# Storing the first layer's weighted one-hots in DRAM and loading them in the third layer's messages

### What is the reference?

```python
# layer 0: neighbour sum
h = jnp.einsum('nf,ef->ne', x, weight)
msgs = vals[:, None] * h[col]
out = jax.ops.segment_sum(msgs, row, num_segments=N_NODES)
...
# layer 2: messages of scalars and vectors, weighted with a filter W of each edge
W = (h @ Wf2 + bf2) * rcut_ij[:, None]
m_s = s2 * W[:, :2 * F]
m_v = (v2.reshape(e, 2 * F, 3) * W[:, 2 * F:4 * F, None]).reshape(e, 6 * F)
...
agg = jax.ops.segment_sum(x_ij, idx_i, num_segments=n)
...
x = x + _L0_gnn_ref(_layernorm(x, axis=-1), L0_gnn_weight, src, dst, edge_weight)
...
x = x + _L2_gnn_ref(_layernorm(x, axis=-1), src, dst, edge_attr_20, edge_weight, edge_attr_3, ...)
```

### What was edited?

`aggregate` gets an argument `keep`, which layer 0 gives: SyncE stores each four one-hots (256 KB) in a DRAM tensor `hots`, and VectorE waits for the store before it writes a one-hot buffer again. VectorE's loop over the chunks is unrolled in all three uses of `aggregate`. `vector_messages` loads four one-hots behind each block of filters, on the same queue and semaphore, and its one-hot instruction is gone. Declarations of tiles and semaphores are left out below.

```diff
@@ def aggregate @@
-        hot = [s.sb(f"hot{j}", [P, P]) for j in range(DEEP)]
+        hots = s.sb("hots", [P, DEEP, P])
+        hot = [hots[:, j, :] for j in range(DEEP)]
...
+            if keep is not None:
+                @block.sync
+                def _(sp):
+                    for b in range(CH // QUAD):
+                        j = b % (DEEP // QUAD)
+                        sp.wait_ge(marked, QUAD * (b + 1))
+                        sp.dma_start(keep[:, b * QUAD:(b + 1) * QUAD, :], hots[:, j * QUAD:(j + 1) * QUAD, :])\
+                            .then_inc(kept[j], 16)
+                    for sem in kept:
+                        sp.wait_ge(sem, 16 * (CH // DEEP))
...
-                def one_hot(chunk, j):
+                def one_hot(chunk):
+                    j = chunk % DEEP
                     dve.wait_ge(summed, chunk + 1)
-                    low = rec[:, bass.ds(chunk, 1), lo:lo + 1].rearrange("p a b -> p (a b)")
+                    if keep is not None and chunk >= DEEP:
+                        dve.wait_ge(kept[chunk // QUAD % (DEEP // QUAD)], 16 * (chunk // DEEP))
+                    low = rec[:, chunk, lo:lo + 1]
...
                 for j in range(LEAD):
-                    one_hot(j, j)
-                with dve.Fori(0, LOOPS - 1) as i:
-                    for j in range(DEEP):
-                        if j % KNOWN == 0:
-                            tiles = tiles_of(nc, c, dve, order, i * DEEP + j)
-                        one_hot(i * DEEP + j + LEAD, (j + LEAD) % DEEP)
-                        add(i * DEEP + j, j, tiles)
...
+                    one_hot(j)
+                for chunk in range(CH):
+                    if chunk % KNOWN == 0:
+                        tiles = tiles_of(nc, c, dve, order, chunk)
                     if chunk + LEAD < CH:
-                        one_hot(chunk + LEAD, (j + LEAD) % DEEP)
...
+                        one_hot(chunk + LEAD)
+                    add(chunk, tiles)
@@ def vector_messages @@
-        hot = [s.sb(f"hot{j}", [P, P]) for j in range(MADE)]
+        hot = [s.sb(f"hot{b}", [P, QUAD, P]) for b in range(BLOCKS)]
...
-            engine.wait_ge(filed[q // QUAD % BLOCKS], 16 * (q // QUAD // BLOCKS + 1))
+            engine.wait_ge(filed[q // QUAD % BLOCKS], 32 * (q // QUAD // BLOCKS + 1))
...
+                    sp.dma_start(hot[b % BLOCKS][:], c.hots[:, b * QUAD:(b + 1) * QUAD, :])\
+                        .then_inc(filed[b % BLOCKS], 16)
...
-                    pe.wait_ge(marked, q + 1)
+                    wait_filter(pe, q)
...
-                def one_hot(q):
-                    dve.tensor_scalar(hot[q % MADE][:], c.iota[:, 0:P], c.rec_s[:, q, S_LO:S_LO + 1],
-                                      c.rec_s[:, q, S_W:S_W + 1], ALU.is_equal, ALU.mult).then_inc(marked, 1)
...
                         dve.tensor_tensor(d[:, 0, :], d[:, 0, :], d[:, 1, :], ALU.add).then_inc(halved, 1)
-                        one_hot(q)
                         dve.wait_ge(halved, q + 1)
                         dve.tensor_tensor(d[:, 0, :], d[:, 0, :], d[:, 2, :], ALU.add).then_inc(dotted, 1)
```

More of the change, by code:

```diff
@@ L161, in __init__ @@
         self.rows = dram("rows", [4 * N, D])
+        self.hots = dram("hots", [P, CH, P])
         self.slot = sb("slot", [P, 2, EP], I32)
@@ L822, in tiles_of, with aggregate @@
     return tiles
-def aggregate(nc, c, tag, order, rec, index, lo, weight, table, total, clear=False, ahead=None, dense=None):
+def aggregate(nc, c, tag, order, rec, index, lo, weight, table, total, clear=False, ahead=None, dense=None, keep=None):
     with Stage(nc, tag) as s:
@@ L838, in aggregate @@
         loaded = s.sem("loaded")
+        kept = [s.sem(f"kept{b}") for b in range(DEEP // QUAD)] if keep is not None else []
         flat = total[:, :, :].rearrange("p t d -> p (t d)")
@@ L878, in one_hot @@
                     if weight is None:
-                        dve.tensor_scalar(hot[j][:], c.iota[:, 0:P], low, None, ALU.is_equal).then_inc(marked, 1)
+                        dve.tensor_scalar(hot[j], c.iota[:, 0:P], low, None, ALU.is_equal).then_inc(marked, 1)
                     else:
-                        w = rec[:, bass.ds(chunk, 1), weight:weight + 1].rearrange("p a b -> p (a b)")
-                        dve.tensor_scalar(hot[j][:], c.iota[:, 0:P], low, w,
+                        dve.tensor_scalar(hot[j], c.iota[:, 0:P], low, rec[:, chunk, weight:weight + 1],
@@ L883, in one_hot, with add @@
                                           ALU.is_equal, ALU.mult).then_inc(marked, 1)
-                def add(chunk, j, tiles):
-                    tile = tiles[j % KNOWN]
+                def add(chunk, tiles):
                     dve.wait_ge(summed, DEEP + chunk + 1)
                     dve.wait_ge(added, LEAD + chunk)
-                    there = flat[:, bass.ds(tile * D, D)]
-                    dve.tensor_tensor(there, there, part[j % LEAD][:], ALU.add).then_inc(added, 1)
+                    there = flat[:, bass.ds(tiles[chunk % KNOWN] * D, D)]
+                    dve.tensor_tensor(there, there, part[chunk % LEAD][:], ALU.add).then_inc(added, 1)
@@ L892, in _ @@
                 for j in range(LEAD):
-                    one_hot(j, j)
-                with dve.Fori(0, LOOPS - 1) as i:
-                    for j in range(DEEP):
-                        if j % KNOWN == 0:
-                            tiles = tiles_of(nc, c, dve, order, i * DEEP + j)
-                        one_hot(i * DEEP + j + LEAD, (j + LEAD) % DEEP)
-                        add(i * DEEP + j, j, tiles)
-                for j in range(DEEP):
-                    chunk = (LOOPS - 1) * DEEP + j
+                    one_hot(j)
@@ L902, in _ @@
+                for chunk in range(CH):
+                    if chunk % KNOWN == 0:
+                        tiles = tiles_of(nc, c, dve, order, chunk)
                     if chunk + LEAD < CH:
-                        one_hot(chunk + LEAD, (j + LEAD) % DEEP)
-                    if j % KNOWN == 0:
-                        tiles = tiles_of(nc, c, dve, order, chunk)
-                    add(chunk, j, tiles)
+                        one_hot(chunk + LEAD)
+                    add(chunk, tiles)
             @block.tensor
@@ L924, in sums @@
                         pe.wait_ge(landed[j][0], landed[j][1] + (i + 1) * 16)
-                        pe.matmul(part[j % LEAD][:], hot[j][:], rows[j][:], start=True, stop=True)\
+                        pe.matmul(part[j % LEAD][:], hot[j], rows[j][:], start=True, stop=True)\
                             .then_inc(summed, 1)
@@ L1758, in vector_messages @@
         filed = [s.sem(f"filed{b}") for b in range(BLOCKS)]
-        placed, begun, mixed, marked, halved, dotted, outer, scaled, vectored, summed, added, loaded = (s.sem(n) for n in (
-            "placed", "begun", "mixed", "marked", "halved", "dotted", "outer", "scaled", "vectored", "summed", "added",
+        placed, begun, mixed, halved, dotted, outer, scaled, vectored, summed, added, loaded = (s.sem(n) for n in (
+            "placed", "begun", "mixed", "halved", "dotted", "outer", "scaled", "vectored", "summed", "added",
             "loaded"))
@@ L1851, in _ @@
                     pe.wait_ge(outer, q + 1)
-                    pe.matmul(part[k][:, 0:D], hot[k][:], mess[k][:, P:P + D], start=True, stop=True)
-                    pe.matmul(part[k][:, D:2 * D], hot[k][:], mess[k][:, P + D:P + 2 * D], start=True, stop=True)\
+                    pe.matmul(part[k][:, 0:D], hot[q // QUAD % BLOCKS][:, q % QUAD, :], mess[k][:, P:P + D], start=True, stop=True)
+                    pe.matmul(part[k][:, D:2 * D], hot[q // QUAD % BLOCKS][:, q % QUAD, :], mess[k][:, P + D:P + 2 * D], start=True, stop=True)\
                         .then_inc(summed, 1)
@@ L1990, in layer0_messages @@
         prepare(nc, c, a, w0)
-    aggregate(nc, c, "l0a", 0, c.rec_s, S_OTHER, S_LO, S_W, c.rows[0:N, :], c.X)
+    aggregate(nc, c, "l0a", 0, c.rec_s, S_OTHER, S_LO, S_W, c.rows[0:N, :], c.X, keep=c.hots)
 def layer0_memory(nc, c, a):
```

### What did one profiled run look like?

How to read it: one execution, slowest core, us unless ns; L and a number is a source line. 1 busy time by engine, 2 the same in 40 slices (tenths; PEclk the granted TensorE clock), 3 DMA queues, 4 the chain that set the end, 5 groups by cost and what they waited for, 6 DMA issues and landing times. The chain is left out here.

```text
span 2664.0 us, 23922 instructions
## 1 busy us (share of the span) xinstructions
PE 2085.1 (78%) x5190; PEld 893.5 (34%) x5190; DVE 1739.4 (65%) x4493; ACT 656.2 (25%) x1801; POOL 1561.3 (59%) x1563
## 2 busy tenths in 40 slices
PE   6986887678878788777989849485788777588975
PEld 3442223234334344333433224243222224133232
DVE  7765774388888878762156850625999992456853
ACT  3530001122222222220000011004777774010000
POOL 5775776477777777765667720003888870047720
PEclk9998999889989998998999979778999998799987
DMA  5556664099999999994267710004666640057711
GB/s 192 210 209 165 209 211 128 25 403 407 405 406 399 406 392 410 399 385 140 80 199 210 203 44 0 8 17 160 222 219 219 205 161 17 0 176 209 209 40 51
DMA packets 184319, 542.87 MB, mean 204 GB/s; under 512 B 47132, under 2 KB 49648, under 8 KB 179392
## 3 DMA queue, kind: packets, MB, share of 16 engines
q0 software_dynamic: 136080, 459.45, 48.2%
q1 hardware_dynamic: 48128, 82.20, 9.5%
HBM read 485.86 MB, written 55.69 MB: 203 GB/s over the span
## 5 line engine op out<-in xcount | busy, mean ns | idle before, releaser
L1559 POOL DMA_INDIRECT m_rows<-in_L_ffn_w_rows,m_memory x512 | 508.4, 993 | 183.2 <-issue 111.3
L1531 PE MATMUL m_out<-m_rows,m_diag 128*128 128x512 f32 x1024 | 495.9, 637 | 131.1 <-ACT m_diag L1497 131.0
L1653 DVE SCALAR_TENSOR_TENSOR m_rows<-XL,m_rows 128x512 f32<-128x512 f32 x512 | 335.1, 689 | 91.9 <-DMA m_rows<-in_L_ffn_w_rows,m_memory 90.3
L1531 PEld LDWEIGHTS m_out<-m_rows,m_diag 128*128 128x128 f32 x1024 | 199.8, 202 | 387.4 <-issue 223.5
L1497 ACT ACTIVATE m_diag<-ident,m_value 128x128 f32<-128x128 f32 x512 | 163.6, 390 | 500.7 <-DVE m_value L1659 500.7
L1852 PE MATMUL t_part<-t_mess,t_hot 128*128 128x512 f32 x288 | 159.5, 635 | 85.6 <-DVE t_mess L1897 68.5
L925 PE MATMUL l0a_part<-l0a_rows,l0a_hot 128*128 128x512 f32 x288 | 155.3, 636 | 47.8 <-DMA l0a_rows<-rows,l0a_at 42.0
L1791 POOL DMA_INDIRECT t_rows<-rows,t_at x144 | 164.8, 1145 | 29.9 <-issue 20.7
L1878 DVE TENSOR_TENSOR tg_total<-tg_total,t_part 128x1024 f32 x144 | 174.2, 1210 | 10.1 <-issue 7.0
L642 POOL DMA_INDIRECT by_dst<-loose_d,slot x136 | 133.0, 978 | 76.8 <-issue 40.2
L339 POOL DMA_INDIRECT by_src<-pre_ring,slot x136 | 134.6, 990 | 59.1 <-issue 39.9
(11 more groups left out here) (394 smaller groups left out, 3062.9 us busy)
## 6 DMA issues: line engine op xcount, KB each, us to landing
t_fil<-by_src SPq DMA_DIRECT2D x36, 1040.0 KB, 5.7
m_rows<-in_L_ffn_w_rows,m_memory POOLq DMA_INDIRECT x512, 6.1
rows<-l1t_row SPq DMA_DIRECT2D x32, 256.0 KB, 2.0
l1w_w<-in_L_gnn_W_rel SPq DMA_DIRECT2D x4, 1024.0 KB
l1h_w<-in_L_gnn_W_ffn SPq DMA_DIRECT2D x2, 2048.0 KB, 7.4
l0a_rows<-rows,l0a_at POOLq DMA_INDIRECT x144, 3.6
l1a_rows<-rows,l1a_at POOLq DMA_INDIRECT x144, 3.7
t_rows<-rows,t_at POOLq DMA_INDIRECT x144, 3.9
```

The lines of the kernel that those rows point to most:

```text
L1531: pe.matmul(out[u][:], diag[slot][:], rows[slot][:, D:2 * D], start=h == 0 and k == 0, stop=h == HEADS - 1 and k == TOPK - 1).then_inc(use ...
L1559: pool.indirect_dma_start(rows[slot][:], None, a["L0_ffn_w_rows"], bass.IndirectOffsetOnAxis(ap=memory[T % 2][:, h * TOPK + k:h * TOPK + k ...
L1653: last = dve.scalar_tensor_tensor(out=rows[first + k][:, 0:D], in0=c.XL[:, T, :], scalar=1.0, in1=rows[first + k][:, 0:D], op0=ALU.mult, o ...
```

### What were the times without the change?

| what | value |
|---|---|
| time, median of 3 | 2669.69 us |
| the profiled execution: time, span | 2665.76 us, 2664.0 us |
| busy share of the span: PE, DVE, ACT, POOL | 78%, 65%, 25%, 59% |
| one-hots of l0a, first and last start | 242.3 and 421.5 us |
| gathers of layer 2's messages, first and last start | 1832.7 and 2177.9 us |
| adds of layer 2's messages (144), first and last start | 1848.4 and 2197.0 us |
| from 1950 to 2050 us: busy PE, DVE, ACT, POOL | 80.37, 97.96, 76.64, 89.12 us |
| the same stretch: TensorE's granted clock, DMA share, rate | 1.00, 0.64, 214 GB/s |
| from 246 to 428 us (l0a): busy PE, DVE, POOL; DMA share, rate | 154.77, 139.44, 134.04 us; 0.69, 206 GB/s |

### Faster or slower?

The edit hardly moved the run time (-0.17%).

The changed kernel takes 2665.19 us, the median of 15 runs (2661.58 to 2668.82), against 2669.63 us of the kernel before, also of 15 runs (2665.23 to 2673.03). The ratio is 0.9983, with a 95% interval from 0.9975 to 0.9991: 4.4 us less (2.4 to 6.7 by the interval), where 20 us were forecast. The profiled execution spans 2664.1 us, as long as the one of before (2664.0), so the two traces are compared by stage and not by span. What hides the gain in the spans lies between layer 0's sums and layer 1's: from the last gather of the one to the first of the other the trace of before took 921.8 us and this one 926.0 us.

A forecast was written before the change was run, and what follows sets the result against it. The prediction took VectorE to bound layer 2's messages and GpSimd's gathers to pace layer 0's sums. Its sum was 2669.7 - 21.6 for the one-hot + 2 for later start and stores = 2650 us, range 2641 to 2663 us.

The forecast's parts named there:

- VectorE binds, as it runs without idle time: Layer 2's messages: VectorE sets the steady pace, adds included; 348.5 us between first and last of 144 adds, 2.44 a chunk.
- The two dot adds move from 0.46 to 0.31 us apart: Layer 2's messages: without the one-hot between them, the dependent adds gain 0.15 us a chunk, 144 x 0.15 = 21.6 us.
- GpSimd's own round is near 2.2 us and fits under VectorE's new 2.29 us: Layer 2's messages: gather, product and about 0.16 us issue leave room, so the gain stays on the path, if barely.
- 1 us for a later start of the messages: Layer 2's messages: 64 KB a chunk more loaded with the filter, eight chunks ahead; a cost of 1 us.
- 1 us for the stores in layer 0: Layer 0's sums: stores of 64 KB a chunk on another queue, behind a ring of 16; 1 us of cost.
- Unrolling VectorE's loop in the sums gives about nothing: All three sums: VectorE isn't the bound there, so unrolling its loop gains about nothing.
- The rival, that the stores slow layer 0 by 29 us: Layer 0's sums: stores delay gathered rows, chunk 1.45 us and not 1.25, ending at 2679 us; chance of slower 0.05.

### Why was the prediction wrong?

The forecast was 2650 us (2641 to 2663), a gain of 20 us; 2665.19 us were measured. Its direction was right, but the small gain came from the few rounds in which GpSimd isn't the limit, not from the steady ones it was worked out for.

**The main cause.** In layer 2's messages GpSimd's own round sets the pace: 0.16 us issue, 1.19 us gather (0.21 us of it a wait for VectorE's product of filter and rows), 0.02 us between and 1.01 us product, 2.38 us a chunk before and after. Taking the one-hot from VectorE shortened VectorE's own round from 2.33 to 2.20 us, and VectorE spent the difference waiting at the next instruction that reads two SBUF operands while GpSimd's product reads SBUF: the product of dots and filter took 0.47 us where it had taken 0.33. With a third of GpSimd's product left out in both kernels, the same change was worth 18.0 us (2662.88 to 2644.88 us); with the whole product, 4.4 us.

**VectorE binds, as it runs without idle time.** Wrong, and it was the reading of the profile that misled: an instruction that is held up by the other engine's product counts as busy, so no idle time doesn't yet mean that the engine sets the pace. VectorE was 97.96 us busy in 100 and was yet held up 0.05 us in each round (0.33 against 0.28 us for the same instruction where no gathers run).

**The two dot adds move from 0.46 to 0.31 us apart, a gain of 0.15 us a chunk.** Right for VectorE alone: 0.32 us apart after, and a round shorter by 0.13 us.

**GpSimd's own round is near 2.2 us and fits under VectorE's new 2.29 us.** This is the step that failed: GpSimd's round is 2.38 us. The gather's 0.99 us in that sum came from the start of the stage, where VectorE's product was nearly over as the gather began. In the steady round the gather begins while VectorE's product of filter and rows (0.41 us) runs, waits for it, and takes 1.19 us. With that product left out, the median gather took 981 ns and the kernel 2646.74 us, where the changed kernel took 2665.19 us. Both engines restart when GpSimd's product ends (in both kernels VectorE's held instruction ends 0.16 us after it, and the gather starts 0.16 us after it), so the same overlap comes back in every steady round, and taking out the one-hot didn't change it. The 2.29 us was off as well: it is the mean distance of the adds, 2.44 us, less 0.15, and that mean holds the long rounds around the loads of tile numbers; the steady round was 2.38 us, and VectorE's own 2.33 us became 2.20 us. So even with a gather of 0.98 us the two engines would have been only 0.03 us apart.

The Trainium skill's page "SBUF — State Buffer", section "Who interferes with whom", tells of a probe in which VectorE's `tensor_tensor` did not stall DMAs issued by GpSimd. Here the measurement decides: the gather's record goes from 0.98 to 1.19 us beside such an instruction.

**1 us for a later start of the messages and 1 us for the stores in layer 0.** Both about nothing. First gather to first add took 15.8 us before and 15.1 after; layer 0's gathers span 179.1 us, and 179.2 before; with the loads of the one-hots taken away but for the first three blocks the kernel took 2664.33 us, as the changed kernel with its 2665.19 us. The rival, that the stores slow layer 0 by 29 us, didn't come.

**Unrolling VectorE's loop in the sums gives about nothing.** Right: layer 1's gathers span 182.5 us (182.7 before), layer 3's 182.7 (182.9).

**Where the 4.4 us come from.** VectorE's shorter round shows only where GpSimd's round isn't the limit: the six chunks after the last gather, 6 x 0.13 = 0.8 us, and the rounds around the loads of tile numbers every eighth chunk, where GpSimd waits for VectorE. Eight chunks, gather to gather around such loads, take 19.43 us before (1889.49 to 1908.92) and 19.29 us after (1891.05 to 1910.34): 17 times 0.14 is 2.4 us. With the 0.7 us at the start this makes 3.9 us, by estimate the whole of the stage's gain in the traces.

### What carries over to other kernels?

When two engines of a stage are both nearly full, add up each one's round from the steady part of the stage and compare the sum with the period, to the hundredth: here GpSimd's 2.38 us was the period, and its gather had to be read there and not at the start. Compare an instruction's duration with that of the same instruction where its neighbour is silent; what it takes longer is a wait that no idle time shows. Work taken from VectorE pays only as far as GpSimd's round. Where both read SBUF, look at which instructions of the two engines overlap: here the gather's wait of 0.21 us was more than the 0.13 us of the one-hot. Whether another order of the instructions wins it back wasn't tried.

### What did the runs show of the hardware?

- VectorE's products with both operands in SBUF stood still for the whole of a GpSimd product: 1.40 us and not 0.41 us (128x256), 0.99 us and not 0.28 us (128x128). The add with one operand in PSUM ran beside it at 1.21 us.
- GpSimd's indirect DMA is held up by them too: 1.19 us where VectorE's 128x256 product ends 0.33 us after the gather's start, 1.01 us where it ends 0.15 us after it, 0.98 us where only the add runs as it starts. A 128x128 add of two SBUF operands holds it up as well: 1.06 us where it ends 0.20 us after the start, and up to 1.35 us where it follows the product at once, in the kernel before with a third of GpSimd's product left out.
- A 128x128 one-hot recorded with 0.33 us was worth 0.13 us of VectorE's round when it was taken out, as it stood between two instructions of which the second needs the first.
